# Differential attention on Trainium2: the second part of a q or k product is made on ScalarE instead of GpSimd

## The chip, the cores and the metric

The kernel runs on one core of one Trainium2 chip. Its time is the device time of that core in microseconds (us). A core has the engines TensorE (PE in the profile), VectorE (DVE), ScalarE (ACT), GpSimd (POOL) and SyncE (SP, which here only issues DMA). They run side by side, each through its own list of instructions in order, and meet only at semaphores. SBUF is the memory on the chip that all engines work from, PSUM the one that TensorE writes.

## The reference

A block of four stages over x of shape (4, 512, 256): differential attention against a context, a top-1 mixture of eight experts, a second cross attention, and a feed-forward with ternary weights. The change touches the first stage alone. There, per batch:

```python
q = (query @ W_q).reshape(b, s, H, 2 * DH).transpose(0, 2, 1, 3)     # H = 16, DH = 16
k = (key @ W_k).reshape(b, s, H, 2 * DH).transpose(0, 2, 1, 3)
q1, q2 = (q[..., :DH], q[..., DH:])
k1, k2 = (k[..., :DH], k[..., DH:])
s1 = jnp.einsum('bhqd,bhkd->bhqk', q1, k1) * SCALE + attn_mask
s2 = jnp.einsum('bhqd,bhkd->bhqk', q2, k2) * SCALE + attn_mask
attn = jax.nn.softmax(s1, axis=-1) - lam * jax.nn.softmax(s2, axis=-1)
out = jnp.einsum('bhqk,bhkd->bhqd', attn, v)
```

An RMS norm per head and a product with W_o follow.

## The kernel before

`diff_attention` (L74) runs over 4 batches x 16 heads x 4 query tiles of 128 rows: 256 **units**, 64 to a batch, numbered u in each batch. Each engine has a function `body(b, u, ...)` that is written out for every unit, so the order on an engine is the order in its body. Units overlap by fixed lags, counted in units: what TensorE turns in unit u belongs to unit u - 11.

In one unit

- TensorE computes two score tiles of 128x512 (`scores`, L353), turns the 128x512 tile of combined attention of 11 units ago (`turn`, L362), and every fourth unit multiplies with the values (L373);
- VectorE combines the two softmax maps of 6 units ago (`combine`, L599: both inputs and the output lie in SBUF), then adds the mask to the unit's two score tiles (`add_mask`, L581: one input in PSUM, one in SBUF). Once in four units, where u % 4 == 1, it first waits for ScalarE's exponentials up to unit u - 2 (`sums`), and once in eight it takes the head outputs from PSUM (L605);
- ScalarE copies the turned tile of 11 units ago out of PSUM (`copy_turned`, L467) and takes two exponentials of 128x512 (`exps`, L459), each of which waits for its `add_mask`. Once in eight units it copies the values (L472).

Beside this run **jobs**, placed by a table `PLAN` of (unit, kind, number, batch). The kind "qk" makes one 128-feature slice of k (even number) or q (odd number). There are eight per batch, and since the matrix product of scores runs in bfloat16, each slice is split into three bfloat16 parts whose sum is the float32 value. A qk job at unit p goes so:

- units p and p + 1: TensorE makes the product in PSUM (L312);
- unit p + 1: ScalarE writes part 1, the product rounded to bfloat16 (`copy_product`, L430), once the DMAs that read the part buffer two jobs ago have landed (`packed0/1`);
- end of unit p + 2: VectorE writes `rest` = product - part 1 in float32 (`split`, L533);
- GpSimd waits for `rest_ready` and writes part 2 = rest + 0 in bfloat16 (L286), then part 3 = rest - part 2 (L288);
- unit p + 4 on SyncE: `pack` (L222) waits for part 3 and issues six DMAs (L226) that copy the parts to `q_packed` or `k_packed`. Where u % 4 == 3, a 1 MB load of the mask (L217) stands ahead of it in the same queue.

Jobs 0 to 5 of the next batch stand at units 39, 43, 47, 51, 55 and 59, jobs 6 and 7 at units 1 and 5 of their own batch. The first batch has another table (1, 5, 8, 17, 21, 25). Thirty jobs run this way. The first two of all, made before the units begin, are split on VectorE alone, and the change leaves them so. Units 8 to 38 of the later batches hold no qk job but the products for the values and the output.

Of the kernel before, what the change touches and what calls it, by code (L numbers as in the profile page):

```python
# [11 lines left out]
ALU = mybir.AluOpType  # L12
# [3 lines left out]
P = 128  # L16
BATCH, SEQ, DIM = 4, 512, 256
# [56 lines left out]
def diff_attention(nc, ctx_outer, T, A):  # L74
# [6 lines left out]
    with ExitStack() as ctx:  # L81
        def sb(name, shape, dt=F32):
            return ctx.enter_context(nc.sbuf_tensor("a_" + name, shape, dt))

        def sem(name):
            return ctx_outer.enter_context(nc.semaphore("a_" + name))
# [14 lines left out]
        part = sb("part", [P, 2, PARTS, SEQ], BF16)  # L101
        rest = sb("rest", [P, SEQ])
# [10 lines left out]
        v = sb("v", [P, TOK_TILES, HEADS // 2, 3, DH])  # L113
# [28 lines left out]
        S = {n: sem(n) for n in names}  # L142
# [17 lines left out]
                      (17, "qk", 5, 0), (21, "qk", 6, 0), (25, "qk", 7, 0)] + [p for p in PLAN if p[3] > 0]  # L160
        ZERO_SLOTS = 26
        TAIL_BANKS = {("turn_o", 0): job_ps, ("turn_o", 1): score_ps[0], ("out", 0): score_ps[1], ("out", 1): score_ps[2]}
        COPY_JOB, SPLIT_JOB, THIRD_JOB, WRITE_JOB, TAIL = 0, 1, 2, 3, 32

        def released(kind, i, c):

# [3 lines left out]
        def plan(first, last):  # L170
            return FIRST_PLAN if first else [p for p in PLAN if not (last and p[3] > 0)]

        def planned(u, first, last, delay=0, half=1):

            return [p[1:] for p in plan(first, last) if p[0] + delay + (half if p[1] == "qk" else 0) == u]

        def head(u):
            return (u // TOK_TILES) % HEADS
# [26 lines left out]
        def by_maps(j):  # L205

            return ((wk, wq)[j][:, :, :].rearrange("p k (f d s) -> p (k f) d s", d=DH, s=MAPS_PER_TILE),
                    raw_w[:, j].rearrange("p k (f s d) -> p (k f) d s", d=DH, s=MAPS_PER_TILE))

        with nc.Block() as block:  # L210
# [60 lines left out]
            @block.gpsimd  # L271
            def _(pool):
                pool.memset(v[:, :, :, 1, :], 0.0).then_inc(S["zero_ready"], 1)
                for i, n in enumerate(("q1", "k1", "q2", "k2")):
                    pool.dma_start(lam_in[:, i, :], A["L0_xattn_lambda_" + n].rearrange("h d -> (h d)").rearrange("(a n) -> a n", a=1)
                                   .broadcast_to([P, HEADS * DH])).then_inc(S["small_in"], 16)
                for g in range(P // DH):
                    pool.dma_start(rms_col[g * DH:(g + 1) * DH, 0:1], A["L0_xattn_rms_scale"].rearrange("(d a) -> d a", a=1)).then_inc(S["small_in"], 16)

                no_change = v[:, 0, 0, 1, 0:1].broadcast_to([P, SEQ])  # L280
                pool.wait_ge(S["zero_ready"], 1)

                def third_part(c, i):

                    pool.wait_ge(S["rest_ready"], c * 8 + i + 1)
                    pool.tensor_tensor(part[:, i % 2, 1, :], rest[:, :], no_change, ALU.add).then_inc(S["part2"], 1)  # L286
                    pool.wait_ge(S["part2"], c * 8 + i + 1)
                    pool.tensor_tensor(part[:, i % 2, 2, :], rest[:, :], part[:, i % 2, 1, :], ALU.subtract).then_inc(S["part3"], 1)  # L288

                def body(b, u, first, last, tail):  # L290
                    for kind, i, o in [] if tail else planned(u, first, last, THIRD_JOB):
                        if kind == "qk":
                            third_part(b + o, i)

                over_batches(pool, body)
# [123 lines left out]
            @block.scalar  # L419
            def _(act):  # L420
                def copy_product(kind, i, c, bank=job_ps):
                    if kind == "in":
                        act.wait_ge(S["in_turned"], c * 4 + i + 1)
                        act.copy((xnT if i >= 2 else ctxT)[:, i % 2, :], bank[:, :]).then_inc(S["in_copied"], 1)
                    elif kind == "qk":
                        act.wait_ge(S["qk_mm"], c * 8 + i + 1)
                        if not (isinstance(c, int) and c == 0 and i < 2):

                            act.wait_ge(S[f"packed{i % 2}"], (c * FEAT_TILES + i // 2) * PACKS)
                        act.activation(part[:, i % 2, 0, :], bank[:, :], ACT.Copy, scale=SCALE if i % 2 else 1.0).then_inc(S["part1"], 1)  # L430
                    elif kind == "v":
                        act.wait_ge(S["v_mm"], c * 2 + i + 1)
                        act.copy(v[:, 2 * i:2 * i + 2, :, 0::2, :].rearrange("p t g m d -> p (t g) m d"), bank[:, :].rearrange("p (g m d) -> p g m d", m=2, d=DH)).then_inc(S["v_copied"], 1)
                    elif kind == "turn_o":
                        act.wait_ge(S["on_turned"], c * 2 + i + 1)
                        act.activation(oT[:, i, :], bank[:, :], ACT.Copy, scale=rms_col[:, 1:2]).then_inc(S["oT_ready"], 1)

                def root(batches):
                    act.activation(rstd[:, 0, batches], moments[:, batches, 1], ACT.Sqrt, bias=T["eps"][:, :]).then_inc(S["act_setup"], 1)

                act.wait_ge(S["dve_setup"], 1)
                root(slice(0, TOK_TILES))
                for n, (kind, i) in enumerate(START):
                    if (kind, i) == ("qk", 0):
                        act.wait_ge(S["w_in"], 32)
                        act.copy(*by_maps(0)).then_inc(S["wk_ready"], 1)
                    copy_product(kind, i, 0, START_BANKS[n])
                act.wait_ge(S["dve_setup"], 2)
                root(slice(TOK_TILES, ALL_TILES))
                act.wait_ge(S["lam_ready"], 1)  # L450
                act.activation(small[:, 1, 0:2 * HEADS], small[:, 0, 0:2 * HEADS], ACT.Exp).then_inc(S["act_setup"], 1)
                act.wait_ge(S["lam_ready"], 2)

                def exps(b, u):
                    h, q = head(u), u % TOK_TILES
                    for m in range(MAPS):
                        act.wait_ge(S["masked"], (b * UNITS + u) * MAPS + m + 1)
                        tile = prob[:, h % 2, q, m, :]
                        act.activation(tile, tile, ACT.Exp, bias=neg_max[:, h % 2, q, m:m + 1], scale=-1.0,  # L459
                                       accum_out=row_sum[:, h % 2, m, q:q + 1]).then_inc(S["exp"], 1)  # L460

                def copy_turned(b, h, k, w):
                    if k == 2 and not (isinstance(b, int) and b == 0 and w < TOK_TILES):

                        act.wait_ge(S["values"], b * HEADS + w // TOK_TILES)
                    act.wait_ge(S["turned"], b * UNITS + w + 1)
                    act.copy(attnT[:, place(h, k), :], turn_ps[w % 2][:, :]).then_inc(S["attnT_ready"], 1)  # L467

                def copy_values(b, w):

                    act.wait_ge(S["values"], b * HEADS + w // TOK_TILES + 1)
                    act.copy(value_part[:, :], value_ps[:, :]).then_inc(S["value_copied"], 1)  # L472

                def body(b, u, first, last, tail):
                    if (s := stage(u, COPY, first, tail)):
                        copy_turned(b, *s)
                    for kind, i, o in [] if tail else planned(u, first, last, COPY_JOB):
                        copy_product(kind, i, b + o)
                    if not tail:
                        exps(b, u)  # L480
                    if (s := stage(u, COPY_VALUES, first, tail)) and s[1] == 0 and s[0] % 2:
                        copy_values(b, s[2])
                    if u % UNITS == OUT_ROOT and not first and (tail or not u >= UNITS):
                        c = b if tail else b - 1
                        act.wait_ge(S["ms_ready"], c + 1)
                        act.activation(small[:, 0, :], small[:, 1, :], ACT.Sqrt, bias=T["eps"][:, :], scale=1.0 / DH).then_inc(S["rms_ready"], 1)
                    if tail:
                        for at, kind, i, _ in PLAN:
                            if kind == "turn_o" and at + COPY_JOB + UNITS == u:
                                copy_product(kind, i, b, TAIL_BANKS[kind, i])  # L490

                over_batches(act, body)

            @block.vector
# [1700 lines left out]
```

## Time and profile before

| | us |
|---|---|
| median of three executions | 1522.07 (1518.13 to 1526.48) |
| the profiled execution | 1528.26 |
| its span in the trace | 1526.4 |
| TensorE busy in the span | 1282.6 (84%) |
| VectorE busy | 1105.7 (72%) |
| ScalarE busy | 869.2 (57%) |
| GpSimd busy | 358.8 (24%) |
| mean TensorE clock granted | 0.92 |

The attention stage takes the first 640 us or so of the span. The shares above are averages over stages that have different limits, so the stage must be read by itself. Instructions on an engine overlap a little in the trace: on ScalarE the next one starts some 0.10 us ahead of the modelled end of the one before. What an instruction costs its engine is therefore the distance from its start to the next start, not its length. Idle times in brackets are counted from the modelled end.

### The profile page before, as it was taken

To read this page: it belongs to the slowest core of one execution; us is meant where nothing else is said; L and a number is where in the kernel's file an instruction comes from. 1 tells how busy PE (TensorE), PEld (TensorE's weight loads), DVE (VectorE), ACT (ScalarE), POOL (GpSimd) and SP (SyncE) were. 2 spreads that over 40 slices of the span, in tenths; PEclk is the share of its full clock that TensorE was granted. 3 is DMA by queue.
4 is the path that set the end of the run, shared out by engine and by line. 5 is a ranking of instruction groups with operands and counts; after the bars stand their busy time and mean duration, and the time that the engine had idled before them with its cause. 6 is when DMAs were issued, how large, how long until landed. Compare 5 with 4: busy or idle time off the path is not lost. (4 is left out here: it accounts for less than half of the span.)

```text
span 1526.4 us, 19755 instructions
## 1 busy us (share of the span) xinstructions
PE 1282.6 (84%) x6068; PEld 701.3 (46%) x6082; DVE 1105.7 (72%) x2494; ACT 869.2 (57%) x1876; POOL 358.8 (24%) x234
## 2 busy tenths in 40 slices
PE   4779878888888887598999948989899999999943
PEld 2344444444543444375999822346224522542332
DVE  5999999999999899540222247653887588667887
ACT  3999989998999899322212105532564156325521
POOL 2212200220022000013000055810770077017500
PEclk8999989997999899869999979999999999999966
DMA  7677844673467333276545450110011001100100
GB/s 220 179 224 212 214 127 134 172 203 122 145 169 214 118 115 111 78 242 230 170 177 200 137 164 23 29 28 14 1 29 29 27 0 28 28 14 1 29 0 28
DMA packets 105728, 167.37 MB, mean 110 GB/s; under 512 B 8872, under 2 KB 63224, under 8 KB 104368
## 3 DMA queue, kind: packets, MB, share of 16 engines
q1 hardware_dynamic: 100352, 158.67, 35.1%
q0 software_dynamic: 1984, 4.72, 1.0%
q10 hardware_dynamic: 3312, 3.02, 0.6%
q8 instruction: 37, 0.61, 0.2%
q14 instruction: 43, 0.35, 0.1%
HBM read 130.74 MB, written 10.47 MB: 93 GB/s over the span
## 5 line engine op out<-in xcount | busy, mean ns | idle before, releaser
L459 ACT ACTIVATE a_prob<-a_prob,a_neg_max 128x512 f32<-128x512 f32 x512 | 367.9, 726 | 33.0 <-DVE a_neg_max L581 32.9
L581 DVE CUSTOM_DVE_ANT_0 a_prob<-a_bank,a_mask 128x512 f32<-128x512 f32 x512 | 333.1, 679 | 2.0 <-PE a_bank L353 2.0
L353 PE MATMUL a_bank<-a_k_packed,a_q_packed 96*128 96x512 bf16 x512 | 191.0, 409 | 93.8 <-DVE a_neg_max L581 75.9
L599 DVE SCALAR_TENSOR_TENSOR a_attn<-a_prob,a_coef 128x512 f32<-128x512 f32 x256 | 210.5, 823 | 16.3 <-PE a_bank L353 13.2
L1736 ACT ACTIVATE c_prob<-c_prob 128x1024 f32<-128x1024 f32 x128 | 135.0, 1056 | 122.3 <-DVE c_prob L1862 121.7
L1862 DVE TENSOR_SCALAR c_prob<-c_scores 128x1024 f32<-128x1024 f32 x128 | 153.6, 1212 | 55.3 <-PE c_scores L1439 53.7
L362 PE MATMUL a_bank<-ident,a_attn 128*128 128x128 f32 x1024 | 168.4, 290 | 6.9 <-ACT a_attnT L467 6.7
L362 PEld LDWEIGHTS a_bank<-ident,a_attn 128*128 128x128 f32 x1024 | 127.1, 147 | 95.6 <-issue 48.2
L1386 POOL TENSOR_TENSOR c_key_sum<-c_key_sum,c_prob 128x1024 f32<-128x1024 f32 x64 | 152.0, 2374 | 8.8 <-POOL c_key_sum L1386 4.1
L1439 PE MATMUL c_scores<-c_qT,kT 64*128 64x512 f32 x512 | 136.4, 643 | 19.1 <-DVE c_prob L1862 13.9
L353 PEld LDWEIGHTS a_bank<-a_k_packed,a_q_packed 96*128 96x128 bf16 x512 | 52.4, 103 | 215.4 <-DVE a_neg_max L581 185.1
L467 ACT COPY a_attnT<-a_bank 128x512 f32<-128x512 f32 x256 | 147.8, 579 | 4.6 <-PE a_bank L362 4.6
L286 POOL TENSOR_TENSOR a_part<-a_rest,a_v 128x512 bf16<-128x512 f32 x30 | 43.9, 1463 | 403.1 <-DVE a_rest L533 403.1
L1386 POOL TENSOR_TENSOR c_key_sum<-c_prob 128x1024 f32<-128x1024 f32 x32 | 75.7, 2365 | 225.8 <-ACT c_prob L1736 225.8
L1450 PE MATMUL c_values<-c_prob,v 128*64 128x512 f32 x512 | 124.1, 608 | 0.0
L1026 ACT ACTIVATE b_hiddenT<-b_bank,b_b_t 128x128 f32<-128x128 f32 x92 | 26.2, 368 | 135.5 <-PE b_bank L952 135.5
L459 ACT ACTIVATION_READ_ACCUMULATOR a_prob<-a_prob,a_neg_max 128x1 f32 x512 | 102.1, 199 | 0.0
L1439 PEld LDWEIGHTS c_scores<-c_qT,kT 64*128 64x128 f32 x512 | 43.7, 189 | 106.1 <-DVE c_prob L1862 59.9
L952 PE MATMUL b_bank<-b_x_slotsT,b_w 128*128 128x128 f32 x736 | 86.5, 280 | 1.3 <-ACT b_x_slotsT L1016 1.3
L952 PEld LDWEIGHTS b_bank<-b_x_slotsT,b_w 128*128 128x128 f32 x736 | 86.3, 196 | 2.2 <-issue 1.7
L1142 DVE TENSOR_SCALAR b_hiddenT<-b_bank,b_b_t 128x128 f32<-128x128 f32 x92 | 25.9, 345 | 81.0 <-PE b_bank L952 81.0
L961 PE MATMUL b_bank<-b_w_all,b_hiddenT 128*128 x368 | 81.5, 379 | 1.8 <-ACT b_hiddenT L1026 1.8
(287 smaller groups left out, 1838.6 us busy)
## 6 DMA issues: line engine op xcount, KB each, us to landing
a_mask<-in_mask_Bx16xSxS_ff_dram SPq DMA_DIRECT2D x64, 1024.0 KB, 5.4
b_w<-in_L_ffn_W_dram SPq DMA_DIRECT2D x24, 1024.0 KB, 4.9
a_k_packed<-a_part SPq DMA_DIRECT2D x96, 128.0 KB, 5.5
a_q_packed<-a_part SPq DMA_DIRECT2D x96, 128.0 KB, 5.7
b_w_all<-in_L_ffn_W_dram SPq DMA_DIRECT2D x8, 1024.0 KB, 12.4
c_recip_b<-c_recip_d SPq DMA_DIRECT2D x14, 512.0 KB, 5.7
x_sorted<-zeros SPq DMA_DIRECT2D x24, 128.0 KB, 5.5
b_x_slots<-x_sorted SPq DMA_DIRECT2D x24, 128.0 KB, 3.0
```

What stands on the lines that cost most here:

```text
L353: pe.matmul(score_ps[n % 4][:, :], q_packed[:, hm, q * P:(q + 1) * P], k_packed[:, hm, :], start=True, stop=True).then_inc(S["scores"], 1)
L362: mm = pe.transpose(turn_ps[w % 2][:, q * P:(q + 1) * P], attn[:, h % 2, q, k * P:(k + 1) * P], ident[:, :])
L459: act.activation(tile, tile, ACT.Exp, bias=neg_max[:, h % 2, q, m:m + 1], scale=-1.0, accum_out=row_sum[:, h % 2, m, q:q + 1]).then_inc(S[ ...
L467: act.copy(attnT[:, place(h, k), :], turn_ps[w % 2][:, :]).then_inc(S["attnT_ready"], 1)
L581: dve.tensor_tensor_reduce(prob[:, h % 2, q, m, :], score_ps[(u * MAPS + m) % 4][:, :], mask[:, h % 2, q, :], -1.0, 3.0e38, ALU.add, ALU.m ...
L599: dve.scalar_tensor_tensor(out=attn[:, h % 2, q, :], in0=prob[:, h % 2, q, 1, :], scalar=coef[:, h % 2, q:q + 1], in1=prob[:, h % 2, q, 0, ...
L952: mm = pe.matmul(psum[2 + 2 * r + f // 4][:, (f % 4) * P:(f % 4 + 1) * P], w1[:, r, k * FF + f * P:k * FF + (f + 1) * P], x_slotsT[:, r, k ...
L1386: s = pool.tensor_tensor(acc, begin, prob[:, p % 2, k, :, :], ALU.add)
L1439: mm = pe.matmul(score_ps[:, 2 * (k % 2) + m, :], kT[part, p, k * P:(k + 1) * P], qT[part, p, :], start=True, stop=True)
L1450: mm = pe.matmul(value_ps[m * HD:(m + 1) * HD, g % 2, :], v[:, k, (2 * g + m) * HD:(2 * g + m + 1) * HD], prob[:, g % 2, k, m, :], start=k ...
L1736: act.activation(tile, tile, ACT.Exp).then_inc(S["exp"], 1)
L1862: dve.tensor_scalar(prob[:, p % 2, k, :, :], score_ps[:, 2 * (k % 2):2 * (k % 2) + 2, :], -CLIP, CLIP, ALU.max, ALU.min).then_inc(S["clipp ...
```

## The change

ScalarE gets a function `second_part` that waits for `rest_ready` and copies `rest` to bfloat16 into part 2. It stands in ScalarE's body at unit p + 3, after `copy_turned` and ahead of `copy_product` and `exps`. GpSimd keeps the subtraction that makes part 3, and waits for `part2` alone. The wait for `zero_ready` and the column of zeros fall away on GpSimd. VectorE, TensorE and SyncE have the same instructions in the same order as before.

```diff
-        COPY_JOB, SPLIT_JOB, THIRD_JOB, WRITE_JOB, TAIL = 0, 1, 2, 3, 32
+        COPY_JOB, SPLIT_JOB, SECOND_JOB, THIRD_JOB, WRITE_JOB, TAIL = 0, 1, 2, 2, 3, 32
...
-                no_change = v[:, 0, 0, 1, 0:1].broadcast_to([P, SEQ])
-                pool.wait_ge(S["zero_ready"], 1)
-
                 def third_part(c, i):
 
-                    pool.wait_ge(S["rest_ready"], c * 8 + i + 1)
-                    pool.tensor_tensor(part[:, i % 2, 1, :], rest[:, :], no_change, ALU.add).then_inc(S["part2"], 1)
                     pool.wait_ge(S["part2"], c * 8 + i + 1)
                     pool.tensor_tensor(part[:, i % 2, 2, :], rest[:, :], part[:, i % 2, 1, :], ALU.subtract).then_inc(S["part3"], 1)
...
+                def second_part(c, i):
+
+                    act.wait_ge(S["rest_ready"], c * 8 + i + 1)
+                    act.copy(part[:, i % 2, 1, :], rest[:, :]).then_inc(S["part2"], 1)
+
...
                 def body(b, u, first, last, tail):
                     if (s := stage(u, COPY, first, tail)):
                         copy_turned(b, *s)
+                    for kind, i, o in [] if tail else planned(u, first, last, SECOND_JOB):
+                        if kind == "qk":
+                            second_part(b + o, i)
                     for kind, i, o in [] if tail else planned(u, first, last, COPY_JOB):
                         copy_product(kind, i, b + o)
```

Lines after the edits on ScalarE's side of the file move with it: what was L459 is L454 in the changed kernel, L467 is L462, L430 is L425, and GpSimd's subtraction goes from L288 to L283.

ScalarE in the stretch of one job before, from part 1 of that job to part 1 of the next (a_part is the buffer of the parts, a_attnT that of the turned tiles):

```order
L430 ACTIVATE a_part<-a_bank 128x512
L459 ACTIVATE a_prob,a_row_sum<-a_prob,a_neg_max 128x512 x2
L467 COPY a_attnT<-a_bank 128x512
L459 ACTIVATE a_prob,a_row_sum<-a_prob,a_neg_max 128x512 x2
L467 COPY a_attnT<-a_bank 128x512
L459 ACTIVATE a_prob,a_row_sum<-a_prob,a_neg_max 128x512 x2
L467 COPY a_attnT<-a_bank 128x512
L459 ACTIVATE a_prob,a_row_sum<-a_prob,a_neg_max 128x512 x2
L472 COPY a_value_part<-a_bank 128x512
```

The same stretch now:

```order
L425 ACTIVATE a_part<-a_bank 128x512
L454 ACTIVATE a_prob,a_row_sum<-a_prob,a_neg_max 128x512 x2
L462 COPY a_attnT<-a_bank 128x512
L454 ACTIVATE a_prob,a_row_sum<-a_prob,a_neg_max 128x512 x2
L462 COPY a_attnT<-a_bank 128x512
L467 CAST a_part<-a_rest 128x512
L454 ACTIVATE a_prob,a_row_sum<-a_prob,a_neg_max 128x512 x2
L462 COPY a_attnT<-a_bank 128x512
L454 ACTIVATE a_prob,a_row_sum<-a_prob,a_neg_max 128x512 x2
L472 COPY a_value_part<-a_bank 128x512
```

The new row L467 (not the L467 of before, which is L462 here) stands two pairs of exponentials behind part 1 of its job, and the pair of the job's third unit stands behind it.

GpSimd in two jobs before, with the semaphores it waits for (a_v holds the zeros):

```order
L286 TENSOR_TENSOR a_part<-a_rest,a_v 128x512 [waits a_rest_ready]
L288 TENSOR_TENSOR a_part<-a_rest,a_part 128x512 [waits a_part2]
L286 TENSOR_TENSOR a_part<-a_rest,a_v 128x512 [waits a_rest_ready]
L288 TENSOR_TENSOR a_part<-a_rest,a_part 128x512 [waits a_part2]
```

And its thirty jobs now:

```order
L283 TENSOR_TENSOR a_part<-a_rest,a_part 128x512 [waits a_part2] x30
```

One instruction of two is left, and it is released by ScalarE instead of by GpSimd's own instruction ahead of it.

## Rows read from the trace of the kernel before

**Rows 1.** Windows view: length, busy of PE, PEld, DVE, ACT, POOL, clock, DMA.
```profile
120.00:180.00 60.00, 52.20 (x267) 25.49 (x264) 59.09 (x155) 55.79 (x142) 15.82 (x12) 0.97 0.82 208
...
540.00:600.00 60.00, 48.78 (x273) 25.46 (x271) 59.20 (x171) 58.47 (x153) 0.00 (x0) 0.91 0.44 140
```

**Rows 2.** Waits view of ScalarE (us, times, longest), 40 to 640, then 180 to 200.
```profile
ACT a_prob L459 <- DVE a_neg_max L581: 30.9, 51, 2.1
...
ACT a_prob L459 <- DVE a_neg_max L581: 1.5, 3, 0.8
```

**Rows 3.** The timeline of VectorE, jobs at 124.51, 133.64 and 142.78: start, length, line.
```profile
124.51 0.68 DVE L533 SCALAR_TENSOR_TENSOR a_rest<-a_bank,a_part 128x512 f32<-128x512 f32 x1
125.11 0.74 DVE L599 SCALAR_TENSOR_TENSOR a_attn<-a_prob,a_coef 128x512 f32<-128x512 f32 x1
...
126.99 1.54 DVE L599 SCALAR_TENSOR_TENSOR a_attn<-a_prob,a_coef 128x512 f32<-128x512 f32 x1
...
133.64 0.68 DVE L533 SCALAR_TENSOR_TENSOR a_rest<-a_bank,a_part 128x512 f32<-128x512 f32 x1
...
136.33 1.34 DVE L599 SCALAR_TENSOR_TENSOR a_attn<-a_prob,a_coef 128x512 f32<-128x512 f32 x1
...
142.78 0.68 DVE L533 SCALAR_TENSOR_TENSOR a_rest<-a_bank,a_part 128x512 f32<-128x512 f32 x1
```

**Rows 4.** The timeline of GpSimd at the jobs of 124.51 and 133.64.
```profile
125.27 1.48 POOL L286 TENSOR_TENSOR a_part<-a_rest,a_v 128x512 bf16<-128x512 f32 x1 [29.76 <-DVE a_rest L533]
126.82 1.16 POOL L288 TENSOR_TENSOR a_part<-a_rest,a_part 128x512 bf16<-128x512 f32 x1
...
135.96 1.16 POOL L288 TENSOR_TENSOR a_part<-a_rest,a_part 128x512 bf16<-128x512 f32 x1
```

**Rows 5.** Lines L599 and L286: count, shortest/median/longest in ns, first and last start.
```profile
L599 DVE SCALAR_TENSOR_TENSOR a_attn<-a_prob,a_coef x256: 733/748/1551, 43.3 to 616.2; 128x512 f32<-128x512 f32 x128
...
L286 POOL TENSOR_TENSOR a_part<-a_rest,a_v x30: 1038/1477/1481, 40.4 to 490.2; 128x512 bf16<-128x512 f32 x30
```

**Rows 6.** The timeline of ScalarE at both jobs, with its idle time in brackets.
```profile
125.68 0.57 ACT L467 COPY a_attnT<-a_bank 128x512 f32<-128x512 f32 x1
126.49 0.72 ACT L459 ACTIVATE a_prob<-a_prob,a_neg_max 128x512 f32<-128x512 f32 x1 [0.25 <-DVE a_neg_max L581]
...
129.17 0.72 ACT L459 ACTIVATE a_prob<-a_prob,a_neg_max 128x512 f32<-128x512 f32 x1 [0.69 <-DVE a_neg_max L581]
...
135.33 0.58 ACT L467 COPY a_attnT<-a_bank 128x512 f32<-128x512 f32 x1
135.79 0.74 ACT L459 ACTIVATE a_prob<-a_prob,a_neg_max 128x512 f32<-128x512 f32 x1
...
138.31 0.72 ACT L459 ACTIVATE a_prob<-a_prob,a_neg_max 128x512 f32<-128x512 f32 x1 [0.51 <-DVE a_neg_max L581]
```

**Rows 7.** ScalarE from SBUF to SBUF elsewhere: timeline at 1146 us, then the page's groups.
```profile
1146.00 1.67 ACT L1709 ACTIVATE c_act_h<-c_act_h 128x512 f32<-128x512 f32 x3
1147.57 0.57 ACT L1666 COPY c_qT<-c_values 128x512 f32<-128x512 f32 x1
...
L446 ACT COPY a_wk<-a_prob 128x1024 f32<-128x1024 f32 x1 | 2.0, 1970 | 0.3 <-DMA a_prob<-in_L_xattn_W_q_dram 0.3
```

**Rows 8.** SyncE for the job at 272.84, ScalarE's part 1 two jobs on, landing times.
```profile
278.12 0.37 SPq L217 DMA_DIRECT2D a_mask<-in_mask_Bx16xSxS_ff_dram  x1
278.53 4.11 SPq L226 DMA_DIRECT2D a_k_packed<-a_part  x6
...
288.81 0.60 ACT L430 ACTIVATE a_part<-a_bank 128x512 bf16<-128x512 f32 x1 [0.17 <-DMA a_k_packed<-a_part]
...
DMA to landing us min/median/max: 5.6/6.3/6.7
```

**Rows 9.** Windows view at 200 us and VectorE's longest wait for TensorE.
```profile
200.00:204.00 4.00, 4.00 (x16) 1.80 (x16) 3.53 (x10) 3.65 (x9) 0.00 (x0) 0.50 0.46 100
...
206.29 0.75 DVE L599 SCALAR_TENSOR_TENSOR a_attn<-a_prob,a_coef 128x512 f32<-128x512 f32 x1 [2.76 <-PE a_bank L353]
```

## The prediction, made before the changed kernel ran

> **What bounds the kernel now.** I read the windows view first. Between 120 and 180 us VectorE is busy 59.1 of 60 us and ScalarE 55.8; between 540 and 600 us, where no qk job runs, it is 59.2 and 58.5 [rows 1]. Both engines are close to being the bound of this stage, and TensorE, at 52.2 and 48.8, is not. The waits view says which of the two leads: ScalarE waits 30.9 us in 51 places for VectorE's mask step L581 [rows 2]. So VectorE sets the pace, ScalarE follows a little behind with some 31 us to spare, and any work given to ScalarE must fit in that.
>
> Then I asked why VectorE is full. A combine (L599) takes 0.74 us, except in some places where it takes 1.54 or 1.34 [rows 3, 5]. I counted all of its rows over a microsecond: 27, of which 18 are near 1.54 and 9 near 1.34, one in each of 27 of the thirty jobs. Each runs into GpSimd's L288. At 126.99 the combine starts, GpSimd has been in L288 since 126.82 and ends at 127.98, and the combine ends at 128.53, some 0.6 after that [rows 3, 4]. The same at 136.33: GpSimd from 135.96 to 137.12, combine ends at 137.67. The combine stands still until GpSimd is done. The converse shows too: L286 starts at 125.27, when the combine of 125.11 is running, and takes 1.48, and the shortest L286, which met no combine, took 1.04 [rows 3 to 5]. Whichever starts second waits. The stalls sum to 18 x 0.80 + 9 x 0.60 = **19.8 us of VectorE**. The mask step doesn't suffer. Two jobs lie 124.51 to 142.78 = 18.27 us apart, eight units [rows 3]; 1.40 of that is stall, so VectorE needs 16.87.
>
> **GpSimd's part of the change.** L286 goes; its 30 x 1.48 us were never waited for by VectorE (they began while a combine ran), so that alone is worth nothing. L288 stays, as the new L283, at 1.16 us alone. What counts is when it starts. I count from the start of the split. The combines of the next units start at 0.60 and 2.48 (at 0.60 and 2.69 in every other job), and L288 started at 2.31 in both kinds [rows 3, 4].
>
> **ScalarE's part.** No row shows a copy of 128x512 from SBUF to bfloat16. The nearest is L1709, SBUF to SBUF on the same shape: three in a row from 1146.00 until the next instruction at 1147.57, so 0.52 us apart and 0.63 long [rows 7]. A copy out of PSUM is cheaper, 0.46 apart (135.33 to 135.79) [rows 6], the strided L446 dearer, 1.97 for 1024 columns, so 0.98 for half [rows 7]. I take 0.53, since source, target and shape agree, and keep 0.46 and 0.98 as ends. Thirty of them are 15.9 us.
>
> The Trainium skill, VectorE: DVE Perf Modes, section on the TRN2 errata, gives for ScalarE from SBUF 224 cycles plus one per column at 1.2 GHz; as an estimate from that page the copy costs (224 + 512) / 1200 = 0.61 us, not the 0.52 of the trace, and the sum below would come out some 30 x 0.08 = 2.4 us smaller; the measured rows decide.
>
> Where does the copy land? In the first kind of job (124.51) ScalarE's `copy_turned` of unit p + 3 starts at 125.68, so the copy starts 0.46 later at 126.14, 1.63 after the split's start, when `rest` is ready for 0.9 us. It ends at 2.26 and L283 starts some 0.08 later (L286 followed the end of the split by 0.08 [rows 3, 4]), at 2.34. That is 0.14 ahead of the combine at 2.48: **taken alone, this stall stays**. In the second kind (133.64) the copy starts at 135.79, ends at 2.78 and L283 comes at 2.86, after the combine of 2.69. The combine goes first, L283 waits until the combine lets go at about 3.3 (L286, which came 0.16 behind a combine's start, lost 0.44 and so was free 0.60 behind it) and ends near 4.45; the combine after that comes one unit of 1.88 later (0.60 to 2.48), at 4.57. This stall goes, 0.60.
>
> But ScalarE does not stay where it is. In two jobs it idles 0.25 + 0.69 + 0.51 = 1.45 us as listed [rows 6]; each idle is counted from a modelled end that lies 0.10 behind the point where the next could start, so it is 1.75, and ScalarE needs 16.52 of the 18.27. Two copies make 17.58, more than VectorE's 16.87. As soon as one stall goes, **ScalarE becomes the slower one** and falls behind until VectorE waits for its exponentials (once in four units). VectorE, once released, reaches the split some 2.1 us later (a unit and the small steps of the sums); ScalarE meanwhile has two turned copies, part 1 and four exponentials ahead, another turned copy, and then the new one, about 3 x 0.46 + 0.5 + 4 x 0.71 + 0.6 = 5.3. So the copy ends near 3.2 behind the split, and L283 starts about 3.3: behind the combine of 2.48 in the first kind of job too. So I expect nearly all the 27 stalls gone, and the pace set by ScalarE: 18.27 - 17.58 = **0.69 us gained per two jobs**, half of what VectorE gets back.
>
> The sum. Jobs 0 to 5 of three batches are nine such pairs: 9 x 0.69 = 6.2. Jobs 6 and 7, three pairs: both stalls are 0.80; here ScalarE's listed idle over the pair is 1.5 in three places [rows 2], so 1.5 + 0.3 - 1.06 = 0.8 each, together 2.3. The first batch has three stalls of 0.80 among six jobs and more idle on ScalarE; VectorE gets back 2.4, and I take 1.8, since ScalarE must make up three copies there that meet no stall. Together **10.3 us**. Nothing behind the stage hides it: the next stage begins when this one has ended. Against its own time the profiled execution goes from 1528.3 to 1518.0. It lies 6.2 over the median; for the median I take the same 10.3 off 1522.07: **1512 us**.
>
> Queues behind the new wait: on ScalarE two exponentials and, in the unit after, `copy_turned`, for which TensorE waits; but `rest` is there 0.9 us before ScalarE comes for it, so it doesn't wait. On SyncE, part 3 was done 3.5 us after the split's start and is now done near 4.5. For jobs 0 to 5 this queue first waits for the mask step at about 5.3 (278.12 for the job at 272.84 [rows 8]; 4.5 without the stall), so nothing is lost. For jobs 6 and 7 the six DMAs go out 1 us later, and their reader is tens of units away.
>
> **Rivals.** (a) *The stall stays.* The copy ends so early that L283 is ahead of the combine by 0.14 in the first kind, and ScalarE never lags enough. For it: the 0.14 computed above, and that ScalarE has idle time in every job. Against: the second kind frees 0.60 at once. VectorE then needs 17.67 a pair, a gain of 0.60 for nine pairs and 0 for the other jobs: 5.4 us, and down to 0 if L283 comes first in both kinds: 1517 to 1522. The Trainium skill, SBUF — State Buffer, section Who interferes with whom, says that issue order decides who blocks; by that rule and the 0.14, the sum is this rival's, 1517.
>
> (b) *The other way: packs late.* Part 1 of job i + 2 waits for the packs of job i. This is nearly tight today: mask load at 278.12, 5.3 after the split, six issues to 282.64, landing 5.6 to 6.7 after each, and ScalarE's part 1 at 288.81 waited 0.17 for them [rows 8]. If ScalarE lags 1.4 us more than now, L283 starts after 4.3, just when the combine of unit p + 4 takes VectorE (4.36), waits for it and ends at about 6.1, 1.6 behind the mask load. The sixth issue starts some 3.5 behind the first, and if it takes the longest landing of today, 6.7, the packs are there at 6.1 + 3.5 + 6.7 = 16.3, while part 1 is due 15.97 - 0.69 = 15.3 after the split: ScalarE, then the bound, stands for 1.0 us in each of the 18 jobs 0 to 5. That is 18 less the 10.3: +8, **1530**. It decides at a copy that ends over 4.3 us behind the split; I reckon 3.2.
>
> (c) *A dear copy.* At 0.98 ScalarE needs 18.48 for two jobs, 0.21 more than now: 12 x 0.21 is +3, 1525. From 0.87 on there is no gain.
>
> (d) *TensorE's clock.* At 200 to 204 us it was granted 0.50, the 1.2 GHz level, while it was busy throughout, and VectorE then waited 2.76 us for scores [rows 9]; the later batches show the same. If fuller stretches spare it, some 3 x 2.4 us more are gained, 1505; if a slow stretch falls on another product, as much is lost.
>
> **Chances.** Forecast 0.57 (1509 to 1515, so 0.05 of it is within the half per cent), (a) 0.20, (c) and small losses to packs or clock 0.11, (d) as a gain 0.05, (b) or worse 0.07. A measurement tells about 0.5% from no change, 7.6 us, so faster means under 1514.5 and slower over 1529.7. Faster: 0.52 + 0.05 = 0.57. Same: 0.05 + 0.20 + 0.11 = 0.36. Slower: 0.07. The range leaves out the ends: from 1503, where all 19.8 us of stall go, to 1523, which takes in (a) and most of (c).
>
> **What would show it.** L599's longest instances: gone, or fewer than ten over 1.2 us, if I am right; 18 left by (a). Pitch of the new copy 0.50 to 0.55. Two jobs 17.5 to 17.7 us apart. VectorE waiting for ScalarE's L454 in L599, 3.0 us in all before, at 8 or more, and ScalarE's wait for L581 down from 30.9 to about 15. The packs: no wait of L425 for a DMA over 0.2 us. I am wrong if the stalls are gone and the pair still takes 18.3, or if the stage gains and a later one gives it back.

## The result, and the profile after

The changed kernel takes 1520.10 us at the median of 22 executions (1514.78 to 1522.21), the kernel before 1524.06 of 22 (1518.13 to 1528.12). The ratio is 0.9969 with a 95% interval of 0.9961 to 0.9978: faster, but by 0.31% where 0.7% was forecast, and inside the half per cent. The time lies in the range. The gain is 4 to 5 us instead of 10.3.

The two profiled executions differ by more, 1526.4 against 1514.6 us of span. Of these 11.8 us, 8.6 are gone when the attention stage ends. The rest is scatter: in the thirteen traces of this study, of any kernel, what follows the stage takes between 885.6 and 889.0 us, 888.9 in the first trace of before and 885.7 in that of after.

The page, after, its groups for ScalarE's exponential, VectorE's combine and GpSimd's subtraction (busy, mean ns | idle before, releaser):

```profile
L454 ACT ACTIVATE a_prob<-a_prob,a_neg_max 128x512 f32<-128x512 f32 x512 | 375.4, 756 | 14.3 <-DVE a_neg_max L584 14.1
...
L602 DVE SCALAR_TENSOR_TENSOR a_attn<-a_prob,a_coef 128x512 f32<-128x512 f32 x256 | 193.6, 757 | 21.1 <-PE a_bank L348 16.9
...
L283 POOL TENSOR_TENSOR a_part<-a_rest,a_part 128x512 bf16<-128x512 f32 x30 | 37.6, 1254 | 440.1 <-ACT a_part L467 440.1
```

ScalarE's idle time ahead of its exponentials has more than halved, 33.0 to 14.3 us: the copies went in there. The mean combine fell from 823 to 757 ns, 17 us of VectorE in all. And VectorE's waits for TensorE's scores L348 are 16.9 us where they were 13.2.

The timeline of VectorE from the job of 123.50 to the one of 141.11, the pair of [rows 3]:

```profile
123.50 0.69 DVE L536 SCALAR_TENSOR_TENSOR a_rest<-a_bank,a_part 128x512 f32<-128x512 f32 x1
...
125.98 0.75 DVE L602 SCALAR_TENSOR_TENSOR a_attn<-a_prob,a_coef 128x512 f32<-128x512 f32 x1
...
139.02 0.75 DVE L602 SCALAR_TENSOR_TENSOR a_attn<-a_prob,a_coef 128x512 f32<-128x512 f32 x1 [0.34 <-ACT a_prob L454]
...
141.11 0.68 DVE L536 SCALAR_TENSOR_TENSOR a_rest<-a_bank,a_part 128x512 f32<-128x512 f32 x1
```

GpSimd in the same stretch, against [rows 4]:

```profile
126.70 1.18 POOL L283 TENSOR_TENSOR a_part<-a_rest,a_part 128x512 bf16<-128x512 f32 x1 [31.94 <-ACT a_part L467]
```

And ScalarE's copy:

```profile
143.52 0.71 ACT L467 CAST a_part<-a_rest 128x512 bf16<-128x512 f32 x1
144.04 0.82 ACT L454 ACTIVATE a_prob<-a_prob,a_neg_max 128x512 f32<-128x512 f32 x1
```

Read together: the subtraction comes 3.20 us behind the split's start (126.70 - 123.50), after the combine of 125.98 has begun, and the combine takes 0.75 where it took 1.54. Two jobs lie 141.11 - 123.50 = 17.61 us apart, where they lay 18.27. VectorE now waits for ScalarE once in the pair (0.34). The copy costs ScalarE 0.52 (143.52 to 144.04).

Where ScalarE has no lag yet, a job behaves as worked out for that case: at the split of 269.73 the subtraction starts 2.33 later, and the combine of 272.21 takes 1.56. That is so at two of the three first jobs after a stretch without jobs in this trace, and at one of three in the second. Four combines over a microsecond are left in this trace, three in the second, of 27.

The forecast also named 8 us or more for VectorE's waits for ScalarE's exponentials. They are 3.3 us in this trace and 4.3 in the second, hardly more than the 3.0 before, so this sign missed. It is the length of a pair and copy_twice below, and not these waits, that show ScalarE setting the pace.

One more thing stands in the traces that the forecast had not looked for. L283 hardly meets the combines any more, but it starts later, and there it meets another instruction of VectorE with its inputs in SBUF: the small one that computes the coefficients (L590 before, L593 now; 128x4, once in four units). Line view of both (shortest/median/longest in ns), then the longest with what it ran into:

```profile
L590 DVE SCALAR_TENSOR_TENSOR a_coef<-a_row_sum,a_neg_lam,a_row_inv x64: 209/216/640, 42.1 to 613.9; 128x4 f32<-128x4 f32 x64
...
L593 DVE SCALAR_TENSOR_TENSOR a_coef<-a_row_sum,a_neg_lam,a_row_inv x64: 209/218/1051, 40.7 to 605.0; 128x4 f32<-128x4 f32 x64
...
183.79 1.16 POOL L283 TENSOR_TENSOR a_part<-a_rest,a_part 128x512 bf16<-128x512 f32 x1 [11.67 <-ACT a_part L467]
...
183.92 1.05 DVE L593 SCALAR_TENSOR_TENSOR a_coef<-a_row_sum,a_neg_lam,a_row_inv 128x4 f32<-128x4 f32 x1
```

Before, one of the 64 is long (0.64 us, a stall of 0.4). Now nine are, in either trace, by 3.6 and 3.5 us together. None lies in jobs 0 to 5 of the three later batches; they lie in the first batch, in jobs 6 and 7 and right behind these.

To see where the gain went I divide the stage by the start of VectorE's reciprocal `invert_sums`, which stands once in four units, so there are 64 marks. The last of the 63 intervals, in which the stage runs out, is left aside. Sums of the others in two traces each:

| intervals of four units | before | after | gain | forecast |
|---|---|---|---|---|
| jobs 0 to 5 of three batches, 18 | 164.4, 165.0 | 159.8, 160.3 | 4.6 | 6.2 |
| jobs 6 and 7, 6 | 55.4, 55.4 | 52.1, 52.3 | 3.2 | 2.3 |
| first batch, units 5 to 28, 6 | 56.2, 56.2 | 55.8, 56.3 | 0.1 | 1.8 |
| the other 32 | 288.7, 285.7 | 289.8, 288.7 | -2.0 | 0 |
| sum | 564.8, 562.4 | 557.6, 557.6 | 6.0 | 10.3 |

So in the places where the forecast put nothing, some 2 us are lost, and jobs 0 to 5 give less. The 2 us are not clear of scatter: the two traces of before differ by 3.0 there. In the pairs of jobs 0 to 5 at full clock the gain is as worked out or somewhat more, with 17.6 to 17.7 us a pair and three of 17.3. The pairs that miss it hold an interval like the first row here (windows view: length, busy of PE, PEld, DVE, ACT, POOL, then granted clock):

```profile
303.28:313.08 9.80, 8.77 (x41) 4.27 (x41) 8.51 (x24) 9.80 (x26) 1.16 (x1) 0.83 0.81 223
```

The kernel before has such intervals too:

```profile
438.34:447.47 9.13, 8.26 (x37) 3.89 (x36) 9.13 (x24) 8.23 (x23) 2.64 (x2) 0.81 0.79 187
```

This one was granted 0.81 of the clock, so part of it ran at the 1.2 GHz level, and still it takes 9.13 us with VectorE busy in all of it. The first trace of before has three such intervals among its 18, of 9.12, 9.13 and 9.13 us: no more than those at full clock. In the changed kernel the same interval is mostly 8.56 or 9.05 at full clock and 9.80 in the row above, with VectorE waiting 1.3 us for scores. Not every slow interval costs there, and in before one does. Over two traces each, 7 of the 36 intervals of these jobs lie below full clock in either kernel. In before six cost nothing and one 0.5 us (9.65). In the changed kernel three cost nothing or little (9.04, 9.05 and 8.82), and all seven together leave the sums 3.3 us above what the same jobs take at full clock in fill_after below (158.4 a trace). This became the theory: **the stalls were cover**. While VectorE stood still behind GpSimd, TensorE caught up on a slow stretch; with the stalls gone the same slow stretch is in the time.

### The profile page after: what moved, and what is told of

It reads as the page before. It is cut to its first block and busy times, and to the rows that moved or that the text cites. A ratio compares the mean times of both kernels' runs of the same rounds, so it can differ in the third digit from the quotient of the medians.

```text
span 1514.6 us, 19754 instructions
## 1 busy us (share of the span) xinstructions
PE 1275.3 (84%) x6068; PEld 699.3 (46%) x6082; DVE 1092.6 (72%) x2494; ACT 880.4 (58%) x1906; POOL 317.7 (21%) x204
## 5 line engine op out<-in xcount | busy, mean ns | idle before, releaser
L454 ACT ACTIVATE a_prob<-a_prob,a_neg_max 128x512 f32<-128x512 f32 x512 | 375.4, 756 | 14.3 <-DVE a_neg_max L584 14.1
L348 PE MATMUL a_bank<-a_k_packed,a_q_packed 96*128 96x512 bf16 x512 | 187.3, 409 | 81.8 <-DVE a_neg_max L584 66.3
L602 DVE SCALAR_TENSOR_TENSOR a_attn<-a_prob,a_coef 128x512 f32<-128x512 f32 x256 | 193.6, 757 | 21.1 <-PE a_bank L348 16.9
L462 ACT COPY a_attnT<-a_bank 128x512 f32<-128x512 f32 x256 | 155.2, 608 | 4.7 <-PE a_bank L357 4.6
L348 PEld LDWEIGHTS a_bank<-a_k_packed,a_q_packed 96*128 96x128 bf16 x512 | 52.2, 103 | 194.6 <-DVE a_neg_max L584 158.0
L283 POOL TENSOR_TENSOR a_part<-a_rest,a_part 128x512 bf16<-128x512 f32 x30 | 37.6, 1254 | 440.1 <-ACT a_part L467 440.1
L454 ACT ACTIVATION_READ_ACCUMULATOR a_prob<-a_prob,a_neg_max 128x1 f32 x512 | 117.8, 230 | 0.0
L1442 PEld LDWEIGHTS c_scores<-c_qT,kT 64*128 64x128 f32 x512 | 43.8, 190 | 105.8 <-DVE c_prob L1865 59.8
```

The costliest lines, as they stand in the source:

```text
L348: pe.matmul(score_ps[n % 4][:, :], q_packed[:, hm, q * P:(q + 1) * P], k_packed[:, hm, :], start=True, stop=True).then_inc(S["scores"], 1)
L602: dve.scalar_tensor_tensor(out=attn[:, h % 2, q, :], in0=prob[:, h % 2, q, 1, :], scalar=coef[:, h % 2, q:q + 1], in1=prob[:, h % 2, q, 0, ...
L1442: mm = pe.matmul(score_ps[:, 2 * (k % 2) + m, :], kT[part, p, k * P:(k + 1) * P], qT[part, p, :], start=True, stop=True)
```

## The experiments

**Both kernels again.** No edits.

> The changed kernel itself, for a second trace and a second ratio. The first trace shows the attention stage 8.6 us shorter at its end (VectorE's combine of 597.75 at 589.16) and the whole span 11.8 us shorter, while the 22 timed executions differ by 4.0 us at the median. Theory A (the stage's gain is real in every execution, and the rest is scatter of TensorE's clock in the later stages): the stage ends again 7 to 10 us earlier than in the traces of before, the copy to bfloat16 costs 0.52 to 0.56 us of ScalarE, two jobs take 17.6 us, and the time is 0.2 to 0.5% under before. Theory B (the stage's gain depends on where TensorE's clock falls in the stage): the two-job period is the same, but the stage ends only some 4 us earlier.

> The kernel before, unchanged, as a measure of what two runs of one kernel differ by. Both theories: ratio 1.000 within 0.1%. Theory A: the attention stage ends within 1 us of the 597.75 of the first trace and the span is nearer to 1522 than to the 1526.4 of the first trace, which was then a long execution. Theory B: the stage itself ends some 4 us earlier than in the first trace.

Measured: the changed kernel 0.9970 of before (0.9958 to 0.9982), before against itself 1.0003 (0.9987 to 1.0019). The stage ends at 629.5 against 628.9 in the first trace of after, and at 635.3 against 637.5 in the first of before. The gain is real and small. Theory A missed in part: one trace against one gives 5.9 us at the stage's end, less than the 7 to 10 that it asked for (against the first trace of before it gives 8.0), and the stage itself scatters by 2 us in before, where it asked for 1. Theory B asked for some 4 us and has the better of it, since what scatters is the place of the slow stretches inside the stage: in the second trace of after one fell into another job of the first batch (an interval of 10.28), and the one in the second batch cost nothing.

**The copy alone, on top of before.** ScalarE copies part 1 onto itself at the place of the new copy, the same values; GpSimd keeps both instructions. (SyncE's `pack` of the same job waits for the new semaphore `again`; those lines are left out here and below.)

```diff
+                def second_part(c, i):
+
+                    act.wait_ge(S["rest_ready"], c * 8 + i + 1)
+                    act.copy(part[:, i % 2, 0, :], part[:, i % 2, 0, :]).then_inc(S["again"], 1)
```

> The kernel before, with a copy added on ScalarE at the place of the new one (part 1 onto itself, the same values, 128x512 bfloat16) and GpSimd's two instructions left as they are. Theory: ScalarE's idle time takes the copy (16.52 + 1.06 = 17.58 is under the 18.27 of two jobs), the stalls stay, the period stays 18.27 and the time is within 0.15% of before. Rival (ScalarE's idle time lies on the wrong side of what VectorE waits for): each copy shows in the time, up to 15.9 us, 1%.

Measured: 0.9999 (0.9984 to 1.0013). All 27 long combines stay, and two jobs are 122.66 to 140.94 = 18.28 us apart:

```profile
122.66 0.69 DVE L543 SCALAR_TENSOR_TENSOR a_rest<-a_bank,a_part 128x512 f32<-128x512 f32 x1
...
125.14 1.55 DVE L609 SCALAR_TENSOR_TENSOR a_attn<-a_prob,a_coef 128x512 f32<-128x512 f32 x1
...
140.94 0.68 DVE L543 SCALAR_TENSOR_TENSOR a_rest<-a_bank,a_part 128x512 f32<-128x512 f32 x1
```

ScalarE's wait for the mask step fell from 30.9 [rows 2] to 15.7 us. The 15.9 us of copies went into 15.2 us of idle time and cost nothing. While the stalls stand, ScalarE has room.

**The same copy on top of the changed kernel.** Behind the new copy, part 1 once more onto itself.

```diff
                     act.copy(part[:, i % 2, 1, :], rest[:, :]).then_inc(S["part2"], 1)
+                    act.copy(part[:, i % 2, 0, :], part[:, i % 2, 0, :]).then_inc(S["again"], 1)
```

> The changed kernel with one copy more on ScalarE in each job, right behind the new one (part 1 onto itself, the same values); GpSimd's subtraction starts no later than now. Theory (ScalarE sets the pace of the jobs in the changed kernel): the same copy that cost nothing on top of the kernel before now shows; ScalarE needs 17.6 + 1.0 = 18.6 us for two jobs, so the pair goes from 17.6 to 18.2 to 18.6 us and the time rises over the changed kernel by 6 to 14 us, to or above that of the kernel before. Rival (VectorE or TensorE sets it): within 3 us of the changed kernel.

Measured: 1.0048 of before (1.0031 to 1.0065), 1530.91 us at the median, against 1519 to 1520 for the changed kernel: 0.78% or 12 us for 30 x 0.52 = 15.6 us of copies. The pair takes 144.31 - 125.67 = 18.64 us, though only two long combines are left in the whole trace, and VectorE waits for ScalarE in each interval, 15.0 us in the whole stage where the changed kernel has 3.3:

```profile
125.67 0.68 DVE L539 SCALAR_TENSOR_TENSOR a_rest<-a_bank,a_part 128x512 f32<-128x512 f32 x1
...
142.23 0.75 DVE L605 SCALAR_TENSOR_TENSOR a_attn<-a_prob,a_coef 128x512 f32<-128x512 f32 x1 [0.86 <-ACT a_prob L456]
...
144.31 0.68 DVE L539 SCALAR_TENSOR_TENSOR a_rest<-a_bank,a_part 128x512 f32<-128x512 f32 x1
```

The same copy is free in one kernel and costs some three quarters of its price in the other. So in the changed kernel ScalarE sets the pace of the jobs.

**The stall removed without ScalarE.** The kernel before, where GpSimd's subtraction also waits until the combine of unit p + 4 is done.

```diff
+                    if combines > 0:
+                        pool.wait_ge(S["combined"], combines)
                     pool.tensor_tensor(part[:, i % 2, 2, :], rest[:, :], part[:, i % 2, 1, :], ALU.subtract).then_inc(S["part3"], 1)
...
-                            third_part(b + o, i)
+                            third_part(b + o, i, b * UNITS + u - 4)
```

> The kernel before, with one wait more on GpSimd: its subtraction (part 3) waits until the combine of unit p + 4 is done, so it can't be running when that combine starts. ScalarE gets no work. Stall theory: the 27 long combines fall to 0.74 us or nearly, VectorE needs 16.87 us for two jobs against ScalarE's 16.52, so the period falls from 18.27 to 16.9 to 17.1 and the stage ends 13 to 19 us earlier; the time is 0.8 to 1.2% under before. Rival (the pace is set elsewhere, by the packs or by TensorE): the long combines go, yet the period stays over 17.5 and the gain under 8 us.

> late_part3 again, on the same chip as the two with extra products. Both theories: 0.9925 of before within its interval, 0.990 to 0.995, job intervals of four units at 8.34 and 8.54 where TensorE's clock is full.

Measured: 0.9925 (0.9906 to 0.9943) and, on another chip, 0.9913 (0.9891 to 0.9934), 1513.24 and 1511.75 us. **It beats both kernels.** Its longest combine is 0.76 us. In the second trace a pair takes 140.02 - 123.14 = 16.88 us, the 16.87 that [rows 3] give without the stalls:

```profile
123.14 0.69 DVE L535 SCALAR_TENSOR_TENSOR a_rest<-a_bank,a_part 128x512 f32<-128x512 f32 x1
...
125.63 0.75 DVE L601 SCALAR_TENSOR_TENSOR a_attn<-a_prob,a_coef 128x512 f32<-128x512 f32 x1
...
140.02 0.68 DVE L535 SCALAR_TENSOR_TENSOR a_rest<-a_bank,a_part 128x512 f32<-128x512 f32 x1
```

GpSimd in its first job there, released by the combine of 125.63:

```profile
126.52 1.17 POOL L290 TENSOR_TENSOR a_part<-a_rest,a_part 128x512 bf16<-128x512 f32 x1 [1.13 <-DVE a_attn L601]
```

But of the 13 to 19 us expected at the stage's end it shows 9.1 to 15.2 there (626.2 and 622.3 against 635.3 and 637.5), and 11 to 13.7 in the time. Its 18 job intervals sum to 154.7 and 153.2, where 9 x 16.87 = 151.8 was to be had, and its 32 others to 291.5 and 290.5, over both kernels.

Two things are in this besides slow stretches. The later start makes GpSimd's subtraction meet the coefficients instruction here as well: 11 of the 64 take 0.64 to 0.74 us instead of 0.22, 5.5 us together in either trace. So the edit gives VectorE about 15 us back and not all 19.8. And the packs show, at the place that rival (b) named: part 1 waits for a DMA twice in each trace, 1.5 and 0.1 us in the first, 1.1 and 0.3 in the second.

Four more traces than those of after have few long combines or none, and no extra product: these two, both_waits and copy_twice. They have 290.5 to 292.9 us in the 32 other intervals; the three with all stalls (before twice and copy_added) have 285.7 to 288.7. The changed kernel lies between, with 288.7 and 289.8. The excess is in the four intervals that stand right behind the jobs, one per batch: 42.7 to 43.8 against 37.4 to 39.4, and 39.3 and 40.2 in the changed kernel. No combine stalled there in the kernel before, so it isn't cover for a slow stretch in the same interval. The coefficients are up to 2.0 us of it. That the rest is a lag that TensorE brings along from the jobs is likely, but no run shows it.

**Both.** The changed kernel with that wait.

> The changed kernel with the wait of late_part3 on top: GpSimd's subtraction also waits for the combine of unit p + 4. Theory (ScalarE sets the pace, and only the 5 long combines that are left can still be won): within 2 us of the changed kernel, ratio to before 0.995 to 0.998, clearly over the 0.9925 of late_part3. Rival (stalls of VectorE still set the pace): near 0.9925.

Measured: 0.9971 (0.9957 to 0.9986). One combine over a microsecond is left, and the time is that of the changed kernel: the few long combines that remained were worth nothing there.

**The clock.** TensorE gets more to do: the first score product of every odd unit is issued twice into the same bank.

```diff
                         hm = h * MAPS + m
+                        if u % 2 and m == 0:
+                            pe.matmul(score_ps[n % 4][:, :], q_packed[:, hm, q * P:(q + 1) * P], k_packed[:, hm, :], start=True, stop=True)
```

> The same extra product in the kernel before, for comparison. Theory: where stalls of VectorE cover the slow stretches they cost nothing, so keeping the clock up gives less here than it gives the changed kernel: within 3 us of before. Rival (the clock costs both kernels the same): both move alike.

> The changed kernel, with the first score product of every odd unit issued twice into the same bank (0.22 us of TensorE at its full clock each). Theory (the missing part of the gain is lost to stretches at TensorE's 1.2 GHz level, which cost 0.9 to 1.7 us each now that no stall covers them): if the extra work keeps the clock up, there are fewer slow stretches in the attention stage, its job intervals of four units stay at 8.6 to 9.05, and against the kernel before the time is 0.4 to 0.8% less. If it doesn't keep the clock up, the time is 0 to 6 us above the changed kernel and the theory is left untested. Rival (the missing part is something else): fewer slow stretches, the same time.

Measured: before 0.9998 (0.9981 to 1.0014), after 0.9937 (0.9915 to 0.9959), 1523.55 and 1514.31 us on one chip. The same extra work does nothing for the one and 0.3% for the other, which without it stood at 0.9969 and 0.9970. The changed kernel itself wasn't run beside them, but both_waits was, with the same time as the changed kernel: 1519.80 on this chip. The windows view from 100 to 600 us, first the kernel before (its second trace):

```profile
100.00:600.00 500.00, 423.38 (x2252) 220.96 (x2251) 485.59 (x1296) 470.56 (x1190) 63.30 (x48) 0.92 0.57 162
```

the kernel before with the extra product:

```profile
100.00:600.00 500.00, 436.20 (x2361) 224.88 (x2361) 486.45 (x1300) 471.28 (x1192) 63.32 (x48) 0.94 0.56 162
```

the changed kernel (its second trace):

```profile
100.00:600.00 500.00, 424.29 (x2277) 223.01 (x2278) 478.77 (x1312) 484.00 (x1226) 30.01 (x24) 0.92 0.57 163
```

and the changed kernel with the extra product:

```profile
100.00:600.00 500.00, 433.97 (x2408) 226.54 (x2407) 482.26 (x1323) 487.69 (x1237) 28.56 (x24) 0.96 0.57 162
```

The granted clock goes from 0.92 to 0.94 and from 0.92 to 0.96, and none of the 18 job intervals of the filled after is below full clock. They take 158.4 us, and between the two filled kernels all terms of the forecast come out but that of the first batch:

| | before filled | after filled | gain | forecast |
|---|---|---|---|---|
| jobs 0 to 5 | 164.4 | 158.4 | 6.0 | 6.2 |
| jobs 6 and 7 | 55.4 | 53.2 | 2.3 | 2.3 |
| first batch | 56.9 | 56.0 | 0.8 | 1.8 |
| the other 32 | 285.9 | 285.6 | 0.3 | 0 |
| sum | 562.7 | 553.2 | 9.5 | 10.3 |

The time says the same: 1523.55 - 1514.31 = 9.2 us, by the scatter of the executions some 3 us either way. In the changed kernel the extra product took 1.6 us off jobs 0 to 5 and 3.6 off the 32 other intervals, and put 1.0 on jobs 6 and 7; in the kernel before it took 1.3 off the others. So a slow stretch in an interval that had a stall before is the smaller part of what was missing. The larger part lies where neither kernel's combines stall.

**The clock and the wait together.** late_part3 with the doubled product in every odd unit, and in every unit.

> late_part3 (the kernel before, with GpSimd's subtraction held back until the combine of unit p + 4 is done) together with the doubled first score product of every odd unit. Theory: late_part3 gives VectorE its 19.8 us of stalls back and lost part of it to slow stretches of TensorE (one interval of 11.05 us instead of 8.54 in its trace); with the clock kept up the stage ends 3 to 6 us earlier than in late_part3 and the time is 0.988 to 0.991 of before, the best of all. Rival (VectorE, not the clock, limits late_part3): as late_part3, 0.9925.

> The same with the product doubled in every unit, so twice the extra work on TensorE (0.9 us in four units, of 7.3 that it has now). Theory: the clock gains little over late_fill and TensorE comes near the bound: between late_fill and 6 us above it. Rival (more work keeps the clock up further, above all after the job units): 1 to 4 us under late_fill.

Measured, beside late_again's 1511.75 on the same chip: 1510.50 us, 0.9909 (0.9892 to 0.9925), and 1509.32 us, 0.9895 (0.9877 to 0.9912). late_fill came as its theory had it (0.988 to 0.991); late_fill_every is 1.2 us under late_fill, on the side of its rival but within the scatter. The job intervals fall to 152.2 and 152.5 us. The stage ends at 618.4 and 620.9, against 622.3 for late_again and 626.2 for late_part3. The intervals of the three ratios overlap, so that the extra product helps late_part3 as well is seen in the traces and not settled by the times. Doubling it in every unit costs nothing that the times show, so TensorE isn't near the bound there either. The fastest kernel of the study is 1.05% faster than before, three times the gain of the change.

## Why the prediction was right in its mechanism and wrong in its size

- *VectorE sets the pace, with 19.8 us of stall behind GpSimd's L288.* Held. late_part3 touches nothing but the moment of that instruction and gains 0.8%.
- *L286 alone is worth nothing.* Held: late_part3 keeps it, and its combines are all short.
- *The copy costs 0.53.* 0.52 measured. The 0.61 estimated from the Trainium skill, VectorE: DVE Perf Modes, section on the TRN2 errata, is 0.09 too dear here; the row of L1709 was the nearer guide. The ends of 0.46 and 0.98 were not needed.
- *Which stalls go.* Worked out: subtraction at 2.34 without a lag, 2.86 in the second kind of job, 3.3 with a lag. Measured: 2.33, 2.86, and 3.20 to 3.7 once ScalarE lags. That issue order decides who blocks, as the Trainium skill, SBUF — State Buffer, section Who interferes with whom, has it, showed in all three.
- *ScalarE becomes the slower one, 17.58 a pair.* 17.61 measured. copy_added and copy_twice show the turn: the same copy costs nothing before and 12 us after. The sign named for it, 8 us of VectorE waiting for exponentials, missed at 3.3.
- *The packs stay in time (rival b).* Held for the changed kernel: its part 1 waits for no DMA in the first trace and once, 0.17 us, in the second. In late_part3, with shorter pairs, they were late by up to 1.5 us.
- **The step that failed is the sum from the pairs to the stage**, "Together 10.3 us. Nothing behind the stage hides it". It took every interval of eight units at the length of a full-clock one. The kernel before showed intervals at a granted clock of 0.81 that were no longer than others, and I read from this nothing; the time of VectorE's stalls, 1.4 us per pair, had been slack for such a stretch as well. The change gives up slack and pays for stretches: jobs 0 to 5 gave 4.6 for 6.2, and the intervals without jobs lost 2.0, within their scatter, where they had 0. Rival (d) named the clock, but as a coin that falls either way, with 0.05 for the gain, on the one wait of 2.76 us that the profile showed, and not as a loss that becomes likelier when a stall goes. With the clock kept up the sum is 9.5.
- A second term was mis-sized: the first batch, 1.8 forecast, 0.1 measured and 0.8 with the clock kept up. The prediction held L283 against the combines alone and put nothing for the other instructions it could meet at its later start. Over all instructions that stretch beside GpSimd, VectorE's stalls in the first batch fall only from 3.7 to 2.9 us in the first traces: two of the three combine stalls go, and the coefficients' stalls grow from 0.4 to 1.4. VectorE gets 0.8 back there and not 2.4. Where the way from 0.8 to 0.1 went no run settles. Over the stage the coefficients take some 3 us back.
- The third term was mis-sized the other way: jobs 6 and 7 gave 3.2 for 2.3, and 2.3 with the clock kept up. (The prediction's own figures, 1.5 + 0.3 - 1.06, make 0.74 a pair and 2.2 in all.)
- The chances leaned on one full-clock pair. "Within 0.5%" had 0.36 and was the case.

Left open: why the slow stretches fall where they do, how the loss right behind the jobs comes about, and the difference between 6.0 us by the traces and 4.7 us by the ratio (3.4 to 5.9 by its interval), which two traces against two, each with 2 us of scatter, don't resolve.

## What to carry to other kernels

A stall is not only time lost: it is slack for everything else that is sometimes late. Before counting a removed stall in full, look at the intervals in which something else was slow and cost nothing (here a granted clock of 0.81 at an unchanged 9.13 us), since they can cost once the stall is gone: here four of seven did. When two engines block each other over one long instruction, ask first whether the instruction can start at another moment: one semaphore wait on GpSimd gave 0.8%, moving half of its work to a nearly full ScalarE 0.3%. And when an instruction moves to another moment, list everything that it can block there: here an instruction of 0.22 us became 1.05.

## What the runs showed of the hardware

GpSimd and VectorE exclude each other where VectorE reads two tensors from SBUF: the combine of 0.74 us took 1.54 beside a running subtraction, the coefficients of 128x4 took 1.05 for 0.22, and GpSimd's 1.16 took up to 1.67 behind a running combine. The mask step, with one input in PSUM, kept its 0.68 throughout. It isn't only instructions with two tensors: in the first trace of before a COPY of 128x8 from SBUF (L520, at 94.52) took 1.02 for 0.17 beside L288, and in that of after a TENSOR_SCALAR of 128x256 (L527, at 93.62) took 1.28 for 0.41 beside L283. Not expected was how TensorE's clock answered to a little more work: 10 to 13 us more of it in 500 went with a granted clock of 0.94 and 0.96 instead of 0.92, in one trace each, and made the changed kernel 0.3% faster, and the product that was added has no use at all.
